# Six identity matmuls into an unused PSUM bank, ahead of the first down projection of a mixture of experts

**Profile.** How to read it: one execution, slowest core, us unless ns; L and a number is a source line. 1 busy time by engine, 2 the same in 40 slices (tenths; PEclk the granted TensorE clock), 3 DMA queues, 4 the chain that set the end, 5 groups by cost and what they waited for, 6 DMA issues and landing times.

```text
span 452.5 us, 6452 instructions
## 1 busy us (share of the span) xinstructions
PE 340.5 (75%) x2471; PEld 195.2 (43%) x2471; DVE 228.3 (50%) x636; ACT 167.6 (37%) x344; POOL 70.3 (16%) x90
## 2 busy tenths in 40 slices
PE   0858159548484846889999999668899999956892
PEld 0347135437373735433333333433455555632461
DVE  0853724153727293645344779483235363666635
ACT  1011010053333332240112323215988888656640
POOL 8170552320202031000000012100001010110013
PEclk9958559787767765566557999755999999965898
DMA  8400000000000000000000000021000000000001
GB/s 276 151 0 1 1 0 0 1 1 1 0 1 0 1 0 1 0 0 0 1 0 1 1 0 1 0 26 28 2 1 1 1 1 1 4 0 0 0 1 35
DMA packets 9326, 6.19 MB, mean 14 GB/s; under 512 B 8066, under 2 KB 8197, under 8 KB 9043
## 3 DMA queue, kind: packets, MB, share of 16 engines
q1 hardware_dynamic: 7408, 3.78, 3.1%
q10 hardware_dynamic: 1443, 1.86, 1.2%
q0 software_dynamic: 448, 0.18, 0.3%
HBM read 5.31 MB, written 0.69 MB: 13 GB/s over the span
## 4 chain that ended last, share of the span: by engine, by line
PE 51%; DVE 21%; ACT 13%; issue 5%; POOL 5%; DMA 3%; ACTq 0%; POOLq 0%; SPq 0%; DVEq 0%
PE ps L224 44%; ACT SP_ L450 5%; PE ps L1094 3%; DVE SP_ L621 3%; DMA w<-in_w_dram 2%; ACT SP_ L384 2%; ACT SP_ L382 1%; DVE stat L521 1%; POOL rstd L287 1%; DVE up_sb L606 1%; ACT LQ_ L470 1%; PE ps L1256 1%; DVE up_sb L759 1%; DMA qrows<-qp 1%; DVE nmx L614 1%
## 5 line engine op out<-in xcount | busy, mean ns | idle before, releaser
L224 PE MATMUL ps<-TA,w 64*128 64x384 f32 (+1 forms) x240 | 71.1, 695 | 8.2 <-ACT LQ_ L470 3.9
L450 ACT ACTIVATE SP_<-ps 128x1152 f32<-128x1152 f32 x64 | 68.7, 1130 | 19.1 <-PE ps L224 19.0
L284 POOL TENSOR_SCALAR rstd<-mv 96x4 f32<-96x4 f32 x20 | 7.5, 374 | 282.5 <-DVE mv L524 243.8
L407 ACT ACTIVATE up_sb<-ps 128x384 f32<-128x384 f32 (+1 forms) x44 | 21.6, 490 | 73.1 <-PE ps L224 70.7
L224 PE MATMUL ps<-RH,LQ_ 102*128 102x384 bf16 x192 | 41.0, 346 | 7.7 <-DMA LQ_<-qrows 6.2
L224 PE MATMUL ps<-SP_,c 128*32 128x192 f32 x768 | 38.8, 336 | 1.7 <-DVE headq L823 0.9
L224 PEld LDWEIGHTS ps<-TA,w 64*128 64x128 f32 (+1 forms) x240 | 24.2, 237 | 31.0 <-issue 15.1
L224 PE MATMUL ps<-TB,headq 128*96 (+2 forms) x128 | 29.7, 375 | 7.3 <-POOL headq L311 5.7
L759 DVE TENSOR_TENSOR up_sb<-up_sb,ps 128x384 f32<-128x384 f32 (+1 forms) x33 | 18.1, 549 | 27.3 <-ACT up_sb L407 27.1
L224 PE MATMUL ps<-up_sb,c 128*64 128x192 f32 (+1 forms) x176 | 29.8, 425 | 2.7 <-DVE up_sb L763 1.4
L224 PEld LDWEIGHTS ps<-SP_,c 128*32 128x32 f32 x768 | 22.9, 111 | 16.4 <-issue 11.2
(11 more groups left out here) (238 smaller groups left out, 530.9 us busy)
## 6 DMA issues: line engine op xcount, KB each, us to landing
xP<-in_patches_dram SPq DMA_DIRECT2D x6, 256.0 KB, 8.9
w<-in_w_dram ACTq DMA_DIRECT2D x1, 1345.5 KB, 9.0
c<-in_c_dram SPq DMA_DIRECT2D x1, 1195.0 KB, 13.5
out_dram<-Y SPq DMA_DIRECT2D x8, 48.0 KB, 1.6
qrows<-qp SPq DMA_DIRECT2D x2, 144.0 KB, 4.0
LQ_<-qrows SPq DMA_DIRECT2D x16, 18.0 KB
wpT<-in_wpatch_dram ACTq DMA_DIRECT2D x1, 192.0 KB
H<-in_txt_dram ACTq DMA_DIRECT2D x1, 192.0 KB, 14.4
```

The lines of the kernel that those rows point to most:

```text
L224: return nc.tensor.matmul(out_, lhsT, rhs, start=start, stop=stop, **k)
L284: nc.gpsimd.tensor_scalar(out_, in_, eps, None, ALU.add).then_inc(S["veps"], 1)
L407: nc.scalar.activation(silu[0:rows, m % 2, :], ps[0:rows, 3 * (m % 2), 0:CW], ACT.Silu).then_inc(S["silu"], 1)
L450: nc.scalar.activation(TH[:, r % 4, :, :], ps[:, 3 * (r % 2):3 * (r % 2) + 3, 0:CW], ACT.Tanh).then_inc(S["tanh"], 1)
```

**Timings so far.**

| | before |
|---|---|
| timed executions, us | 452.67, 463.42, 467.03 (median 463.42) |
| profiled execution, its own time | 454.45 us |
| span of its trace | 452.5 us |
| mean granted TensorE clock | 0.77 |
| PE / DVE / ACT / POOL busy | 340.5 / 228.3 / 167.6 / 70.3 us |
| chain that ended last, by engine | PE 51%, DVE 21%, ACT 13%, issue 5%, POOL 5%, DMA 3% |

**Task.**

```python
for e in range(NE):                       # NE = 8 experts, HID = 170, two chosen per token
    hh = silu(flat @ w1[e].T) * (flat @ w3[e].T)
    out = out + weights[:, e:e + 1] * (hh @ w2[e].T)
return x + out.reshape(Bx, Tx, Cx)
```

**Change tried.** Before the loop reaches `down(0, 0)`, and behind the spread weights of tiles 0 and 1, TensorE executes six matmuls that are no part of the result: the bf16 identity (128x128) is both the weights and, repeated four times, the 512 moving columns. Each writes all of PSUM bank 7, which nothing reads until `to_tokens(0)` writes it anew. They wait for nothing.

```diff
+            def keep_busy(n):
+                for _ in range(n):
+                    mm(bank(7, 128, 512), idb[:, :], idb[:, :].unsqueeze(1).to_broadcast([128, 4, 128]))
+
             def spread_weights(g, m):
...
             pe.wait_ge(S["wT"], 1)
             for m in range(MT):
+                if m == 2:
+                    keep_busy(6)
                 if m >= 2:
                     down(0, m - 2)
                 spread_weights(0, m)
```

**Outcome.** Run time went down by 3.9%.

| | before | with the six fillers |
|---|---|---|
| timed executions, us | 452.67, 455.25, 463.42, 467.03 | 433.11, 436.84, 437.39, 437.72 |
| median, us | 459.34 | 437.12 |
| ratio to before | | 0.961 (95% interval 0.950 to 0.972) |
| profiled execution, its span | 454.45, 452.5 us | 436.84, 434.9 us |
| mean granted TensorE clock | 0.77 | 0.808 |

The account below looks back on a forecast made before the run. The prediction took TensorE at half clock to bound the mixture for 37.4 us. Mixing executions with and without a gain of almost 16 us, it took about 12 us off 463.4 us: 451 us, range 438 to 465.

Parts of the forecast that it names:

- What bound the kernel in the mixture: Behind the gap, from 206.8 to 244.2 us: TensorE, always busy at clock 0.5; 37.4 us would shrink to 21.6 us.
- The direct cost: At the gap before the first down projection: six matmuls of 1.3 to 2.0 us add 0 to 0.7 us to the path.
- The step that failed: In the mixture: the clock gain of almost 16 us comes only in part of the executions, so about 12 us come off.
- The base: Whole kernel: the median of 463.4 us before the change, from which about 12 us were taken off.
- the low end: Whole kernel: 438 us, from 452.5 us less 15 us, if the clock stays up behind the gap.
- The cause of the fall: TensorE's 1.33 us wait for VectorE before the first down projection was supposed to let the clock fall 2.5 us later.
- The way to the other side: At the gap: clock already low or falling later anyway, down projections delayed 1 to 2.6 us, giving 465 us.

Follow-up runs that it names:

- run 7: Not a follow-up run: in "groups 1 to 3, which run 7 to 65 us later", run is a verb and 7 to 65 us the time behind the six matmuls.

**Why the sign was right and the size too small.**

The forecast was 451 us, with 438 to 465 as the range; four executions with the six added matmuls, the fillers, gave a median of 437.12 us. The gap is the 1.33 us for which TensorE stood still ahead of the first down projection.

- **What bound the kernel in the mixture.** The prediction took it to be bound by TensorE at half its clock: 0.32 us for a matmul record against 0.185 us at the full one, a ratio of 1.73, over 37.4 us, so almost 16 us to be had if the clock stays up. That was right (read off the windows, the low stretch is 37.6 us). With the fillers the granted clock stays at 1.0 from 199 to 271 us, and the stretch from the first down projection to the end of the mixture is 81.76 us before and 65.43 us after: 16.33 us, of 17.6 us between the two profiled executions. This is the main cause of the outcome.
- **The direct cost** was put at 0 to 0.7 us. It was nothing: the first down projection starts 1.83 us behind the start of the spread weights with and without the fillers, since it waits for VectorE either way. Twelve in place of six start it 1.3 us later and gave 438.7 us.
- **The step that failed** is the term of the sum that discounted the gain: "I expect that in part of the executions", so that about 12 us were taken off. It was read off the scatter of the three times before (452.67 to 467.03 us), taken to say that in the others the clock is low before the gap or falls elsewhere, so that filling the gap brings nothing there. The two traces of the kernel before have the same fall behind the gap, 37.6 us at 0.5 in each, and the same 81.76 us. Its executions do differ, but the mean granted clocks of 23 further ones, 0.754 to 0.790, all lie below those of the four with the fillers, 0.808 to 0.83, and all four took 433.11 to 437.72 us: the gain came in every one. With 16 us in place of 12 off 463.4 us the forecast would have been 447 us, in place of 451, so this step explains 4 of the 14 us by which it missed.
- **The base** explains most of the rest. The gain was taken off the median of three executions, 463.4 us; the profiled one took 454.45 us, four executions gave 459.34 us, and three later sets of seven gave 455.1 to 455.3 us. A forecast in us inherits such a median of three. The measured 437.12 us lies just below the low end of 438 us, which was the span of the trace, 452.5 us, less 15 us. A span is about 2 us shorter than the execution's time, and the gain of the whole was 17.6 us between the profiled executions, so the low end left nothing for scatter below it.
- **The cause of the fall.** The prediction supposed that the gap is what lets the clock fall. That was the right place but not the whole cause. With the gap left open to the hundredth (1.33 us) and the six matmuls put one step behind it the clock stayed up, at 437.7 us. With one filler (gap 1.01 us) it fell, 455.1 us; with three (0.58 us) it didn't, 437.2 us. With the gap split by reordering the kernel's own work it fell in the trace taken, while one other execution of that kernel took 438.25 us. What counts in these runs is how much TensorE does in and about the gap; how much is enough lies between one filler and three, and no run shows the rule behind it. The Trainium skill, page "TensorE: Matmul & The Clock Gate", section "What's actually happening", says that "the default state is throttled, and activity releases the throttle"; these runs agree in part. Fillers did bring a fallen clock back, after 6.8 us in place of 37.6 us, but without them TensorE was busy for 35.00 of 35.00 us and the clock stayed at 0.5. Its section "HAM oscillation — how this bites in real kernels" shows a falling clock behind waits of about 3 to 5 us; here the clock fell behind a wait of 1.33 us, and the measurement decides.
- **The way to the other side**, that the six only delay the down projections and give 465 us, didn't come about in any trace. Even five steps late, with the clock fallen at 208.0 us, it was back at 214.8 us, 1.7 us behind the six, and that kernel took 441.3 us. One execution with fillers on 32 rows and columns of the array did take 467.36 us, at a mean clock of 0.751; why is open.

**What to carry to other kernels.**

Where TensorE is busy throughout and the granted clock is 0.5, look for the short wait ahead of the fall: a few matmuls into an unused bank, in time that TensorE spends waiting anyway, cost nothing and here gave 16 us of 455. Value them by the stretch at the low clock times (1 - 1/ratio of the same work at both levels), and only where the chain runs through TensorE: 33 more fillers in the next waits held the clock for 19 us and gave 2 us in the trace, since VectorE and the DMA took the chain over. Where the clock has already fallen, a burst on the path can still pay: with sixteen matmuls of 4.8 us in sum, and the gap left open, the kernel took 447.9 us against 455.1 us.

**What the runs showed of the hardware.**

- The clock had a memory in this kernel. In the same mixture it stayed at 0.5 for some 37 us where it had come in low, with TensorE busy all the time, and at 1.0 for over 60 us where it had come in high, with TensorE busy for 23.27 of 24 us. Dense matmuls in between brought it back early: with six of them put five steps late it was at 0.5 from 208.0 to 214.8 us, with sixteen in group 1 from 206.8 to 220.4 us, and then at 1.0 to the end of the mixture. Without them it comes back by itself 37.6 us behind its fall, in four traces of three kernels (two of the kernel before, one filler, the reordered work); that isn't explained.
- Matmuls on a 32x32 corner of the array held the clock like those on all of it: a median of 437.1 us, and 65.45 us from the first down projection to the end of the mixture, against 65.43 us. Both kinds had 512 columns and took the same time (1.46 and 1.47 us for six), so the part of the array in use made no difference.
- Most of the effect of six small matmuls was in work far behind them: 12.8 of the 16.3 us came from groups 1 to 3, which run 7 to 65 us later.
